# Keys of the first four heads as columns of the value products, in an attention kernel on eight cores

**Profile.** The page is one execution under the profiler, slowest core; times in us unless marked ns, Lnnn a source line. Parts: engine busy times, 40 slices in busy tenths (PEclk is TensorE's granted clock), DMA queues, the critical chain, the costliest instruction groups (busy, mean ns, idle before and its releaser), DMA issues.

```text
span 144.9 us, 3198 instructions; the slowest of 8 cores (143.3 to 144.9 us)
## 1 busy us (share of the span) xinstructions
PE 138.2 (95%) x1283; PEld 106.6 (74%) x1283; DVE 94.4 (65%) x176; ACT 88.6 (61%) x178; POOL 53.5 (37%) x63
## 2 busy tenths in 40 slices
PE   7989969999999999999999999999999999999982
PEld 7864657776677667787787787778777888888761
DVE  0037958499788788976785875867867744062652
ACT  4124379890297696876767867849849855740240
POOL 5812299642006051163341440630710710627110
PEclk9999999999999999999999999999999999999998
DMA  3799810036730000000000000000000000000000
GB/s 80 169 273 291 230 49 22 13 88 167 182 122 2 5 0 0 5 2 0 5 0 0 5 0 0 0 5 0 0 5 0 2 5 0 0 5 0 0 2 23
DMA packets 5693, 6.35 MB, mean 44 GB/s; under 512 B 1427, under 2 KB 5086, under 8 KB 5678
## 3 DMA queue, kind: packets, MB, share of 16 engines
q1 hardware_dynamic: 5390, 6.03, 15.7%
q10 hardware_dynamic: 288, 0.12, 0.3%
HBM read 4.69 MB, written 0.08 MB: 33 GB/s over the span
## 4 chain that ended last, share of the span: by engine, by line
PE 72%; DVE 8%; DMA 7%; SPq 5%; issue 3%; ACT 2%; DVEq 0%
PE val_ps L1043 21%; PE val_ps L1044 19%; PE val_ps L1046 17%; DMA c_rows<-in_ctx 7%; PE sc_ps L1011 4%; DVE mx L743 3%; PE max_ps L975 3%; PE val_ps L901 2%; SPq L396 2%; PE max_ps L921 1%; SPq L398 1%; DVE p_lo L313 1%; ACT aug L575 1%; DVE aug L670 1%; PE val_ps L984 1%
## 5 line engine op out<-in xcount | busy, mean ns | idle before, releaser
L1043 PE MATMUL val_ps<-aug,p_hi 128*128 128x269 f16 (+1 forms) x260 | 71.9, 280 | 0.1
L1044 PE MATMUL val_ps<-aug,p_hi 128*128 128x269 f16 (+1 forms) x260 | 71.5, 278 | 0.0
L1046 PE MATMUL val_ps<-aug,p_lo 128*128 128x269 f16 x240 | 66.8, 278 | 0.0
L743 DVE TENSOR_REDUCE mx<-max_ps 128x2 f32<-128x1024 f32 (+2 forms) x30 | 33.9, 1130 | 15.2 <-PE max_ps L975 10.2
L595 ACT ACTIVATE p<-sc_ps 128x1024 f32<-128x1024 f32 (+1 forms) x40 | 34.8, 870 | 14.5 <-PE sc_ps L1011 14.5
L597 ACT ACTIVATE p_hi<-sc_ps 128x1024 f16<-128x1024 f32 (+1 forms) x40 | 34.9, 872 | 0.0
L319 POOL COPY aug<-v_parts 128x208 f16<-128x208 f16 (+2 forms) x21 | 11.5, 548 | 58.8 <-PE val_ps L1044 58.8
L1043 PEld LDWEIGHTS val_ps<-aug,p_hi 128*128 128x128 f16 (+1 forms) x260 | 25.3, 97 | 7.4 <-issue 1.0
L1044 PEld LDWEIGHTS val_ps<-aug,p_hi 128*128 128x128 f16 (+1 forms) x260 | 25.5, 98 | 3.8
L1046 PEld LDWEIGHTS val_ps<-aug,p_lo 128*128 128x128 f16 x240 | 23.4, 98 | 4.2
L313 DVE TENSOR_TENSOR p_lo<-p,p_hi 128x1024 f16<-128x1024 f32 x20 | 24.5, 1226 | 2.4 <-ACT p_hi L597 2.1
(11 more groups left out here) (135 smaller groups left out, 132.8 us busy)
## 6 DMA issues: line engine op xcount, KB each, us to landing
c_rows<-in_ctx SPq DMA_DIRECT2D x3, 512.0 KB, 10.5
cT_raw<-in_ctxT SPq DMA_DIRECT2D x4, 208.0 KB, 4.9
k_stack<-k_hi SPq DMA_DIRECT2D x8, 103.8 KB, 2.4
image_sb<-in_image SPq DMA_DIRECT2D x1, 536.5 KB, 4.5
cT_raw<-in_ctxT SPq DMA_DIRECT2D x1, 416.0 KB, 7.4
k_stack<-k_lo SPq DMA_DIRECT2D x4, 103.8 KB, 2.4
cT_raw<-in_ctxT SPq DMA_DIRECT2D x1, 349.0 KB, 7.8
values_sb<-in_values SPq DMA_DIRECT2D x1, 228.0 KB, 8.0
```

The costliest lines, as they stand in the source:

```text
L743: nc.vector.tensor_reduce(mx[:, :, c], src[:, :, 0:cut.stop - cut.start], AX.X, ALU.max).then_inc(max_free, 1)
L1043: nc.tensor.matmul(acc, hi, x_hi, start=(s == 0), stop=False)
L1044: last = nc.tensor.matmul(acc, hi, x_lo, start=False, stop=(s == NT - 1))
L1046: nc.tensor.matmul(acc, p_lo[:, par, a, s, :], x_hi, start=False, stop=False)
```

**Starting point.**

| | us |
|---|---|
| median of 3 runs | 145.89 (145.35 to 145.94) |
| span of the profiled execution, slowest core | 144.9 |
| spans of the eight cores | 143.3 to 144.9 |
| PE busy | 138.2 (95%) |
| DVE busy | 94.4 (65%) |
| ACT busy | 88.6 (61%) |
| POOL busy | 53.5 (37%) |

**Task.**

```
q = heads(x @ W_q); k_t = heads(text @ W_k); v_t = heads(text @ W_v)       # 20 heads of 8, text: 1597 x 256
probs_t = softmax(q k_t^T / sqrt(8));  text_out = probs_t v_t
k_ip, v_ip = heads(image @ W_k_ip), heads(image @ W_v_ip)                  # image: the last 4 rows of ctx
qsem = l2norm(probs_t @ text);  ip_n = l2norm(image)
fused = q k_ip^T / sqrt(8) + 0.5 * (qsem @ ip_n^T)
ip_out = (softmax(fused) * spatial_mask) v_ip
out = (text_out + ip_out) @ W_out + b_out + x
```

**Change tried.** The 32 key columns of the first four heads are put beside the values' 160 and the image's 4, so that one product, with the context as the stationary operand, gives 196 columns a slot. ScalarE writes the keys' high part (twice) and VectorE their low part into `k_turn`, with text rows on partitions; TensorE turns it with an identity into `max_ps`, and VectorE copies it into `k_stack`. The `k0` products are gone. The value products run in seven groups of two slots, each as its columns land. Their result is read once, by ScalarE, into `v_rows` (f32); GpSimd splits it into high and low parts head by head, where it copied ready f16 parts before. The image columns are not divided by the image norms ahead of the products: the dots are scaled at the end (`sem_rn`). Columns land in seven transfers, the queries' bundle before the third; `k1` and the maxima of the pairs below 4 are cut at 512 where they were at 416 and 400; the second-score chunk 3 of the first pair moves into its own step. All stage lists are new.

```diff
-    KC = 416
-    K_CUT = [slice(c, min(c + KC, TK)) for c in range(0, TK, KC)]
-    MC = 400
-    M_CUT = [slice(c, min(c + MC, T)) for c in range(0, T, MC)]
+    WIDE = 512
+    K_CUT = [slice(c, min(c + WIDE, TK)) for c in range(0, TK, WIDE)]
+    M_CUT = [slice(c, min(c + WIDE, T)) for c in range(0, T, WIDE)]
...
-        first_sb, wk_first, ip_cols, col_sb = bundle("first_sb", first_in, (NE, QUAD * DH), (NE, IP), (1, 6))
+        first_sb, w_rows, col_sb = bundle("first_sb", first_in, (NE, W_ROW), (1, 3))
+        ip_cols = w_rows[:, :, C:K0]
         keys_sb, wk_rest = bundle("keys_sb", keys_in, (NE, C - QUAD * DH))
         query_sb, wq_plain, xT_sb = bundle("query_sb", query_in, (MG, C), (MG, S))
-        values_sb, wv_ip, ident32 = bundle("values_sb", values_in, (NE, C + IP), (1, P))
...
-        C_CUT = [slice(c, c + KC // 2) for c in range(0, 2 * KC, KC // 2)] + K_CUT[2:]
+        first_landed, ident_landed, keys_landed, query_landed, image_landed, output_landed, bout_landed = (sem(n) for n in (
+            "first_landed", "ident_landed", "keys_landed", "query_landed", "image_landed", "output_landed", "bout_landed"))
+        V_PER = 2
+        C_CUT = [slice(c, min(c + V_PER * P, TK)) for c in range(0, TK, V_PER * P)]
+        NV = len(C_CUT)
+        assert NV * V_PER == NT + 1 and C_CUT[-1].start == T_TAIL
...
-        PE_ORDER = stages_of("""k0 0, k1 0, norms, k0 1, q 0, k0 2, m 0 0, m 0 1, k0 3, m 0 2, k1 1, m 0 3, v 0, turn 0, q 1, s 0, k1 2, s 1,
-            v 1, k1 3, v 2, s 2, v 3, s 3, v 4""")
-        ACT_ORDER = stages_of("""k0 0, k1 0, k0 1, q 0, k0 2, k0 3, rows 0, rows 1, k1 1, v 0, q 1, s 0, k1 2, s 1, v 1, k1 3, rows 2, v 2, s 2,
-            v 3, s 3, v 4, read 0""")
-        DVE_ORDER = stages_of("""k0 0, weights, k1 0, norms, k0 1, q 0, m 0 0, k0 2, m 0 1, k0 3, m 0 2, m 0 3, parts 0, k1 1, turned 0, q 1, v 0,
-            rows 1, k1 2, lo 0 0, v 1, k1 3, v 2, rows 2, lo 0 2, v 3, v 4, lo 0 3, m 1 0, m 1 1, m 1 2, m 1 3, parts 1, turned 1""")
-        POOL_ORDER = stages_of("""const 1, const 2, power, unit, identity, scale 0, rows 0, const 3, const 4, lo 1, first 0, first 1,
-            values 1""")
+        PE_ORDER = stages_of("""v 0, v 1, t 0, v 2, t 1, q 0, v 3, t 2, m 0 0, norms, v 4, t 3, v 5, t 4, m 0 1, v 6, t 5, q 1, t 6,
+            k1 3, m 0 2, m 0 3, half 0, k1 0, turn 0, half 1, s 0, s 1, k1 1, half 2, k1 2, s 2""")
+        ACT_ORDER = stages_of("""hi 0, v 0, hi 1, v 1, hi 2, v 2, q 0, hi 3, v 3, hi 4, v 4, hi 5, v 5, hi 6, v 6, q 1, k1 3, rows 0, k1 0,
+            s 0, rows 1, s 1, k1 1, s 2, k1 2, rows 2, s 3, read 0""")
+        DVE_ORDER = stages_of("""lo_k 0, weights, lo_k 1, out_k 0, lo_k 2, out_k 1, q 0, lo_k 3, out_k 2, m 0 0, lo_k 4, out_k 3, norms, lo_k 5,
+            out_k 4, m 0 1, lo_k 6, out_k 5, out_k 6, m 0 2, m 0 3, parts 0, q 1, k1 3, turned 0, k1 0, lo 0 0, rows 1, k1 1, k1 2,
+            lo 0 2, rows 2, lo 0 3, m 1 0, m 1 1, m 1 2, m 1 3, parts 1, turned 1""")
+        POOL_ORDER = stages_of("""identity, squares, const 1, const 2, const 3, power, const 4, image, values 0, values 1, scale 0, rows 0, lo 1""")
...
+        BANK_TURNS = [stages_of("v 0, q 0, v 4, q 1, k1 0, k1 2"), stages_of("v 1, v 3, v 5, k1 3, k1 1"),
+                      stages_of("v 2, norms, v 6")]
+        BANKS = {stage: bank for bank, turns in zip((val_ps[0], val_ps[1], max_ps[:, 1, :]), BANK_TURNS) for stage in turns}
+        BANK_BEFORE = {stage: before for turns in BANK_TURNS for before, stage in zip(turns, turns[1:])}
+        VALUES_AFTER = [turns[-1] for turns in BANK_TURNS[:2]]
...
+            if m == 0:
+                return sc_ps[c % 2]
+            return sc_ps[0] if m == 1 and c % 2 == 0 else max_ps
...
+        def key_kinds(g):
+
+            slots, rows, _ = v_slots(g)
+            return k_turn[0:rows, slots, :].rearrange("p s (c r) -> p s c r", r=KINDS)
...
+                work.append((2, 3, "s", 0, 3))
...
-            for i in range(len(C_CUT)):
+            for i in range(NV):
                 columns_load(i)
                 if i == 1:
-                    sp.dma_start(keys_sb[:], keys_in).then_inc(keys_landed, 16)
+                    sp.dma_start(query_sb[:], query_in).then_inc(query_landed, 16)
                 if i == 3:
-                    sp.dma_start(query_sb[:], query_in).then_inc(query_landed, 16)
-            sp.dma_start(values_sb[:], values_in).then_inc(values_landed, 16)
+                    columns_again()
+            sp.dma_start(keys_sb[:], keys_in).then_inc(keys_landed, 16)
             for h in range(3):
...
+                nc.gpsimd.tensor_scalar(sem_rn[:, 0, :], ip_rn[:], SEM_SCALE, None, ALU.mult)
+                nc.gpsimd.tensor_scalar(sem_rn[:, 1, :], ip_rn[:], -SEM_SCALE, None, ALU.mult).then_inc(pool_init, 1)
...
+            def split_columns(target, source, count):
+
+                nc.gpsimd.tensor_copy(aug[:, 0, :, target], v_rows[:, :, source]).then_inc(v_hi, 1)
+                pool.wait_ge(v_hi, count)
+                nc.gpsimd.tensor_tensor(aug[:, 1, 0:NT - 1, target], v_rows[:, 0:NT - 1, source], aug[:, 0, 0:NT - 1, target],
+                                        ALU.subtract)
+                return nc.gpsimd.tensor_tensor(aug[0:TAIL, 1, NT - 1, target], v_rows[0:TAIL, NT - 1, source],
+                                               aug[0:TAIL, 0, NT - 1, target], ALU.subtract)
+
+            def image_columns():
+                pool.wait_ge(pro_act, ACT_AT["v", NV - 1])
+                split_columns(slice(IP0, ONE0), slice(C, K0), 1)
+
             def values_of(n):
                 if n >= 2:
                     pool.wait_ge(val_done[n % 2], n // 2)
-                value_columns(nc.gpsimd, n).then_inc(v_cols, 1)
+                split_columns(value_columns(n), slice(n * DH, (n + 1) * DH), n + 2).then_inc(v_cols, 1)
...
+            act.dma_start(ident32[:], ident_in).then_inc(ident_landed, 16)
...
-            def k0(c):
-
-                act.wait_ge(pro_pe, PE_AT["k0", c])
-                cut = K_CUT[c]
-                return nc.scalar.activation(k_stack[:, 0, cut], BANKS["k0", c][:, 0:cut.stop - cut.start], ACT.Identity,
-                                            bias=col_sb[:, K_CONST], scale=col_sb[:, K_SIGN])
+                return nc.scalar.activation(q_part[0][:], BANKS["q", 1][:, 0:S], ACT.Copy, scale=Q_SCALE)
+
+            def hi(g):
+
+                slots, n, src = v_slots(g)
+                act.wait_ge(pro_pe, PE_AT["v", g])
+                act.wait_ge(k_const, 1)
+                return nc.scalar.activation(key_kinds(g)[:, :, :, 0:3:2], src[:, :, K0:W_ROW].unsqueeze(3).to_broadcast(
+                    [n, slots.stop - slots.start, KQ, 2]), ACT.Copy, scale=K_SCALE)
...
-            def v(i):
-
-                slots, n, src = v_slots(i)
-                act.wait_ge(pro_pe, PE_AT["v", i])
+            def v(g):
+
+                slots, n, src = v_slots(g)
+                act.wait_ge(pro_dve, DVE_AT["lo_k", g])
                 act.wait_ge(pool_init, 2)
                 func, scale = (ACT.Copy, X_SCALE) if n == P else (ACT.Identity, col_sb[0:n, V_TAIL])
-                return nc.scalar.activation(v_parts[0:n, 0, slots, :], src, func, scale=scale)
+                return nc.scalar.activation(v_rows[0:n, slots, :], src[:, :, 0:K0], func, scale=scale)
...
+            def lo_k(g):
+
+                dve.wait_ge(pro_act, ACT_AT["hi", g])
+                return lo_of(key_kinds(g)[:, :, :, 1], v_slots(g)[2][:, :, K0:W_ROW], K_SCALE, key_kinds(g)[:, :, :, 0])
+
+            def out_k(g):
+
+                dve.wait_ge(pro_pe, PE_AT["t", g])
+                cut = C_CUT[g]
+                return nc.vector.tensor_copy(k_stack[:, 0, cut], max_ps[:, 0, 0:cut.stop - cut.start])
...
-            def v(i):
-                slots, n, src = v_slots(i)
-                n = n if n == P else TAIL
-                dve.wait_ge(pro_act, ACT_AT["v", i])
-                dve.wait_ge(pool_init, 2)
-                return lo_of(v_parts[0:n, 1, slots, :], src[0:n], X_SCALE, v_parts[0:n, 0, slots, :])
...
-                post_step(k, "fused", nc.vector.scalar_tensor_tensor(
-                    out=part, in0=part, scalar=SEM_SCALE, in1=ip_scores[:, h], op0=ALU.mult, op1=ALU.add))
+                if k == 0:
+                    post_step(k, "dots", nc.vector.tensor_tensor(part, heads_out[:, h, 0:IP], over_ip(rnorm[:, h]), ALU.mult))
+                    post_step(k, "scaled", nc.vector.tensor_tensor(
+                        part, part, sem_rn[:, 0, :].unsqueeze(1).to_broadcast([P, h.stop - h.start, IP]), ALU.mult))
+                else:
+                    post_step(k, "dots", nc.vector.scalar_tensor_tensor(
+                        out=part[:, 0, :], in0=heads_out[:, h.start, 0:IP], scalar=rnorm[:, h], in1=sem_rn[:, 0, :],
+                        op0=ALU.mult, op1=ALU.mult))
+                post_step(k, "fused", nc.vector.tensor_tensor(part, part, ip_scores[:, h], ALU.add))
...
```

(150 more changed lines are left out.)

77 lines of the change are left out of this document (23 added, 54 removed).

**Effect.** Slower: a run takes 9.2% more time than it did.

The changed kernel took 159.35 us, median of 4 runs, where the kernel before took 145.64: a ratio of 1.092 (95% interval 1.088 to 1.096). The profiled execution spans 157.4 us on its slowest core, core 5, where that of the kernel before spans 144.9.

The account below looks back on a forecast made before the run. The prediction took the chain through VectorE's second-pair maxima, not TensorE's 4.4 us less work, to bound the prologue. Maxima at about 33.5 instead of 33.90 us gave 0.4 us less: 145.5 us, range 143.7 to 147.2.

Parts of the forecast that it names:

- The first exponential stays near 21.72 us, perhaps 0.5 us later.: Prologue, ScalarE: turned keys pass four engine steps before the first maxima and the first transfer grows; start at most slightly later.
- the prediction's own starts: Prologue: first exponential near 21.72 us, perhaps 0.5 later; values perhaps 1 to 2 us earlier than 31.78.
- 4.4 us less TensorE work.: Prologue, TensorE: k0 products remove 7.0 us, wider value products add 1.6, thirteen f16 turns about 1; not expected in the time.
- The second pair's maxima at about 33.5 us.: VectorE, behind the prologue: these maxima start at about 33.5 us instead of 33.90, and TensorE waits for them.
- The per-head splits fit GpSimd's idle time.: Pairs' steps after the second pair's maxima: GpSimd's splitting per head adds nothing; all runs as before.
- Early waits that push the first exponential to 23 us, for 147.0 us.: Strongest slower case, prologue: the maxima follow the late exponential, total 147.0 us; slower of any kind had chance 0.31.

**Why the prediction was wrong.**

**The main cause.** The prediction gave 145.5 us, 143.7 to 147.2; the kernel took 159.35 against 145.64. The change took work from TensorE, and its new orders made TensorE wait for others in the prologue, 1.73, 2.39 and 5.11 us on the slowest core; behind the waits the clock that TensorE is granted fell to 1.2 GHz. The first value product slid from 31.78 to 41.39 us, by the end of the second pair 12.48 us were lost, and in the eight pairs behind it nothing more. The parts, as shares of the time before taken from the ratios, with 1% worth 1.46 us: of 9.2%, reordering GpSimd's fills and VectorE's low part of the queries gave back 4.1% (6.0 us), taking two key chunks on ScalarE ahead of two exponentials another 1.6% (2.4 us), and 3.4% (5.0 us) were left. The three reorderings move a few names in three lists and leave the work of the change as it is. Filling TensorE's waits with products that nothing reads, without any reordering, gave back 3.2% (4.7 us); that is the clock's share behind these three waits, and it lies inside the others, as each wait brought part of it. The remaining 5.9% (8.7 us) of that kernel are the waits themselves and whatever else the change costs at full clock.

**"The first exponential stays near 21.72 us, perhaps 0.5 us later."** This is the step that failed. It started at 33.00 us on the slowest core and at 28.32 on the fastest, where the clock was still 1.00 up to there: so 6.6 us of the delay come without the clock, and on the slowest core 4.7 more, from the clock and from columns that landed later. The step added up TensorE's work and took each link of the key's new way (ScalarE, VectorE, TensorE, VectorE) at its length, but did not follow the lists of the four engines line by line. Three things were to be found in them, of which the first two delay the exponential and the third the values:

- VectorE copies the query weights while GpSimd fills three parts of `k_stack`. The copies took 3.6 us each where they had taken 0.22, and ended with the fills; with the fills moved ahead they took 0.22 again and the kernel 157.32 us. Before the change the two fills ahead of the copies ended at 7.64 us and the copies began at 10.25.
- The first large key product needs a bank that VectorE frees with the queries' low part, and this stood behind the first maximum; the turn of that maximum stands behind the key product in TensorE's list. The turn came 3.7 us after the maximum was ready. With the low part alone moved ahead it came 0.28 us after, and the kernel took 156.48 us.
- The values' accumulator is last used by a key chunk that ScalarE took behind the third score chunk's exponentials. So the values could not start before those were done, 5.11 us after TensorE had run out of work. With the other two reorderings made and two key chunks moved ahead the wait was 2.86 us. Counted from the first exponential the values started 8.4 us behind it (41.39 - 33.00), within the 7.6 to 8.6 us that the prediction's own starts give, so this wait was contained in its forecast, and only the clock behind it was not.

**The clock had no term in the sum.** In the profile before the granted clock is 1.00 throughout the prologue, and the prediction carried that over to a kernel with less work for TensorE and longer ways between its products. On the slowest core it was 0.50 from 15 to 20 us and again from 41 to 45. With the three waits filled by products that nothing reads the kernel took 154.70 us, with seven of eight cores at 0.995 or above. The Trainium skill, "TensorE: Matmul & The Clock Gate", section "What's actually happening", says that the throttled state is the default and that activity releases it. By that rule the trace agrees: the products that nothing reads brought the clock, which seven of eight cores had at 0.940 to 0.956, to 0.982 to 1.000 on all eight.

**"4.4 us less TensorE work."** Right in kind, a little too much in size. With the waits filled and the clock at 1.00 the value products measured 7.8 + 1.6 + 0.9 = 10.3 us instead of 9.8, against 8.5 before instead of 8.2, and the thirteen turns of the new key columns about 1.9 us instead of 1. So 7.0 us went and 3.7 came: 3.3 us less. None of it showed in the time, as the prediction said of most of it: TensorE's sum was not what set the start of the pairs.

**The second pair's maxima at about 33.5 us.** They started at 45.71 us on the slowest core. The prediction put them 11.3 us behind the first exponential (33.5 - 22.2), held there by ScalarE's and VectorE's work, where the kernel before had 12.2 (33.90 - 21.72). At full clock that is what the change gives: with the waits filled it was 11.4 us (39.76 - 28.36), and with all three reorderings, at half clock for part of the way, 11.0 (37.32 - 26.34). In the change as it is it was 12.7 (45.71 - 33.00), so nothing was saved: VectorE idled 1.41 us ahead of these maxima for the pair's last exponential, whose scores TensorE made at half clock. The work was sized right; the start and the clock were missed.

**"The per-head splits fit GpSimd's idle time."** Right: from the second pair to the tenth the distance between the two kernels stays at 12.48 us.

**Early waits that push the first exponential to 23 us, for 147.0 us.** This was the prediction's strongest way to the other side. It named the right mechanism and gave it 1.3 us where it took 11.3 on the slowest core.

**What stays open.** Of the 5.0 us that all three reorderings leave, the traces show where they lie, and no run takes them away: the first exponential at 26.34 us (21.72 before), with the first products at 7.10 instead of 4.59 (197.5 + 256 KB must land ahead of them where it was 39 + 208; that the bytes are the reason was only argued); then the half clock in the first pair's step. With the three reorderings and the first bundle issued ahead of the columns the exponential came at 24.54 and the values at 30.68, and the time was 150.43 us, within the uncertainty of the 151.17 without the bundle's move. How much of the rest is clock and how much the late maxima was not separated: the waits were filled only in the kernel without the reorderings. That fill also left a wait in front of the first products, and behind it a stretch of lower clock on one core (2.18 us, then 0.75 from 5 to 10 us), so the clock's whole share may be somewhat above 4.7 us.

**What to carry to other kernels.**

When a change rewrites the orders of several engines, a sum of the work of the busiest one says little: follow the first long chain through every list, and for each wait ask what stands ahead of the awaited instruction in its own list, above all where the release of a PSUM bank is the awaited thing. Put a term for the clock beside every new wait of TensorE; here it cost 4.7 us next to waits of 9.2 us in sum. And before TensorE's work is cut, see whether the next engine in the chain can start earlier for it: with all three reorderings and the first bundle sent ahead, the values started 1.1 us earlier than before the change and the slowest core still ended 3.4 us later.

**What the runs showed of the hardware that was not expected.**

- A small f32 copy in SBUF on VectorE, 0.22 us by itself, took 3.58 to 4.25 us on two cores while GpSimd filled another tile, and was held through three fills of 1.49 us in a row, not let in between them. VectorE's scalar-tensor operations that read PSUM kept their length beside the same fills (0.30 us at 8.54 us, during the first of them).
- The same program at the same place kept the clock or lost it: after a wait of 2.25 us core 1 stayed at 1.00 in the windows from 10 to 20 us, while core 5 fell to 0.50 after one of 1.73 us. The cores of this one execution ran from 152.7 to 157.4 us in that way, where those of the kernel before lay within 1.6 us.
